# Head stacks in two 64-row halves, and maxima added by selection matmuls

**Profiler page.** The page is one execution under the profiler, slowest core; times in us unless marked ns, Lnnn a source line. Parts: engine busy times, 40 slices in busy tenths (PEclk is TensorE's granted clock), DMA queues, the critical chain, the costliest instruction groups (busy, mean ns, idle before and its releaser), DMA issues.

```text
span 510.8 us, 13011 instructions; the slowest of 8 cores (494.7 to 510.8 us)
## 1 busy us (share of the span) xinstructions
PE 383.2 (75%) x4828; PEld 309.4 (61%) x4828; DVE 280.7 (55%) x929; ACT 206.2 (40%) x519; POOL 101.2 (20%) x175
## 2 busy tenths in 40 slices
PE   1459776777686878878999999885678548977686
PEld 0337555556574656657998898554556426655566
DVE  6556665654566776774422434764754235666442
ACT  1214343353343453445555566242333403342244
POOL 7321133211211232110000110122311201132110
PEclk9999888899978996899999999998988866997779
DMA  5675664550656332200000220515320353453300
GB/s 143 88 117 106 124 97 99 102 196 15 82 95 53 47 59 40 35 4 2 1 2 5 29 31 13 54 24 45 37 31 2 27 37 34 49 46 39 33 2 21
DMA packets 59060, 26.35 MB, mean 52 GB/s; under 512 B 50215, under 2 KB 56488, under 8 KB 58920
## 3 DMA queue, kind: packets, MB, share of 16 engines
q1 hardware_dynamic: 59000, 25.54, 34.2%
HBM read 10.02 MB, written 0.26 MB: 20 GB/s over the span
## 4 chain that ended last, share of the span: by engine, by line
issue 78%; POOL 16%; PE 2%; DMA 2%; ACT 1%; SPq 0%; POOLq 0%; DVE 0%; ACTq 0%
POOL PARTS L426 5%; POOL RSTD L402 4%; POOL XB L418 4%; POOL PT L421 3%; DMA ROW<-rows 2%; PE OB L1040 1%; PE T L1027 1%; POOL GATE L413 1%; ACT PT L840 0%; PE OB L1007 0%; PE MB L1017 0%; ACT L840 0%; POOLq L417 0%; POOL CRSTD L406 0%; POOLq L147 0%
## 5 line engine op out<-in xcount | busy, mean ns | idle before, releaser
L792 ACT ACTIVATE PT<-T 77x512 f32<-77x512 f32 (+1 forms) x144 | 81.1, 592 | 111.9 <-PE T L986 110.0
L508 DVE TENSOR_REDUCE NEGM<-S 128x4 f32<-128x308 f32 (+1 forms) x144 | 83.0, 595 | 26.9 <-PE S L972 25.6
L972 PE MATMUL S<-QKS 125*128 125x128 bf16 (+1 forms) x576 | 54.3, 232 | 37.4 <-DMA QKS<-PARTS 35.4
L972 PEld LDWEIGHTS S<-QKS 125*128 125x128 bf16 x576 | 40.6, 112 | 54.9 <-DMA QKS<-PARTS 39.4
L402 POOL TENSOR_TENSOR RSTD<-VE,NHALF 128x1 f32<-128x1 f32 x55 | 30.1, 548 | 210.9 <-DVE VE L456 210.9
L986 PE MATMUL T<-QKS 128*128 128x128 bf16 (+1 forms) x576 | 57.6, 236 | 8.7 <-DMA QKS<-MT 5.3
L426 POOL TENSOR_TENSOR PARTS<-QK,PARTS 128x256 bf16<-128x256 f32 x36 | 24.1, 669 | 184.6 <-ACT PARTS L827 184.6
L515 DVE RECIPROCAL REC<-OB 128x128 f32<-128x128 f32 x36 | 34.5, 957 | 40.4 <-PE OB L1007 40.3
L799 ACT ACTIVATE XT<-A,COL 128x128 f32<-128x128 f32 x55 | 25.2, 458 | 74.2 <-PE A L917 74.1
L986 PEld LDWEIGHTS T<-QKS 128*128 128x128 bf16 (+1 forms) x576 | 42.9, 117 | 19.0 <-ACT PT L792 6.4
L917 PE MATMUL A<-TILE,XN 128*128 128x128 f32 x55 | 19.9, 361 | 42.9 <-DVE XN L462 39.8
(11 more groups left out here) (125 smaller groups left out, 550.0 us busy)
## 6 DMA issues: line engine op xcount, KB each, us to landing
QKS<-PARTS SPq DMA_DIRECT2D x216, 64.0 KB
W<-weights SPq DMA_DIRECT2D x14, 512.0 KB, 4.9
ROW<-rows SPq DMA_DIRECT2D x1, 896.0 KB, 8.6
W<-weights SPq DMA_DIRECT2D x3, 256.0 KB, 6.5
QKS<-QKS SPq DMA_DIRECT2D x1, 640.0 KB, 8.2
QKS<-MT SPq DMA_DIRECT2D x36, 12.0 KB
X<-x SPq DMA_DIRECT2D x1, 320.0 KB, 3.6
TILE<-tiles SPq DMA_DIRECT2D x1, 320.0 KB, 4.6
```

The source lines that it names most:

```text
L508: nc.vector.tensor_reduce(NEGM[:, it.n % 2, u:H:4], S_BANK[u % 2][:, 0:4 * it.keys].rearrange("p (h k) -> p h k", h=4), AX.X, ALU.max, neg ...
L792: nc.scalar.activation(PT[0:it.keys, it.n % 2, 4 * u:4 * u + 4, :].rearrange("p h s -> p (h s)"), T_BANK[u % 2][0:it.keys, :], ACT.Exp, sc ...
L972: last = nc.tensor.matmul(bank[:, i * it.keys:(i + 1) * it.keys], stack_of(it, h, 0, MAX_AT, S), stack_of(it, h, 1, MAX_AT, it.keys), star ...
```

**Starting point.**

| | us |
|---|---|
| median of 3 runs | 516.66 |
| lowest and highest run | 512.78, 516.74 |
| span of the profiled execution, slowest core | 510.8 |
| TensorE busy | 383.2 (75%) |
| VectorE busy | 280.7 (55%) |
| ScalarE busy | 206.2 (40%) |
| GpSimd busy | 101.2 (20%) |

**Computes.**

```python
scores = jnp.einsum('bid,bjd->bij', q, k) * SCALE      # per head, 8 elements deep
probs = jax.nn.softmax(scores, axis=2)
out = jnp.einsum('bij,bjd->bid', probs, v)
x = batch_to_heads(out) @ Wo + bo + x
```

**Modification.**

- A stack is cut in two halves of 64 partitions, one for the even and one for the odd heads. Partition r + 8 j holds product r; a product DMA writes 16 partitions, 8 apart, and the stack has 8 head places instead of 16. Each score matmul is 64 deep and reads one half.
- The q and k projections give the even heads' columns to the lower 64 partitions and the odd heads' to the upper 64: two matmuls of 64 strided weight columns each instead of one of 128. The q and k biases and the block router's weights are loaded in the new order by DMAs of their own.
- The maxima no longer go into the stack. Their turned parts stay in the tile MT, and each head gets a second matmul, with a constant selection matrix (PICK), which adds its three parts to the turned scores in PSUM. The seventh DMA is gone; TensorE waits for MT itself, after the first four turned score matmuls.
- At the start each stack is cleared by one memset of zeros, and PICK is built from the identity.

```diff
--- before.py
+++ after.py
@@ -27,10 +27,12 @@
 PRODUCTS = ((0, 0), (0, 1), (1, 0), (1, 1), (0, 2), (2, 0))
-ROWS = DH * len(PRODUCTS)
-MROWS = 3
-MAX_AT = 128 - MROWS
-ONE_ONE = 1 + 0x3F80 * 2.0 ** -23
+
+
+HALF = 64
+HH = H // 2
+STEP = 8
+MPART = 3
 STACKS = 4
...
@@ -160,6 +163,8 @@
         COL = sb("COL", [128, N_COLS])
         ROW = sb("ROW", [128, len(ROWS_BC), D])
         TILE = sb("TILE", [128, len(TILES), D])
+        BQK = sb("BQK", [128, len(QK_BIASES)])
+        RW1 = sb("RW1", [128, D])
         IDENT_B = sb("IDENT_B", [128, 128], BF16)
         MASK = sb("MASK", [128, 4, 128], BF16)
         NHALF = sb("NHALF", [128, 1])
@@ -191,13 +196,16 @@
         QK = sb("QK", [128, 2, 2, S])
         PARTS = sb("PARTS", [128, 2, 6, S], BF16)
-        QKS = sb("QKS", [128, STACKS, H, 2, S], BF16)
+        QKS = sb("QKS", [128, STACKS, HH, 2, S], BF16)
         V32 = sb("V32", [128, SLOTS, H, 4 * DH])
-        NEGM = sb("NEGM", [S, 2, H])
-        MRES = sb("MRES", [S, 2, H])
-        MPARTS = sb("MPARTS", [S, 2, MROWS, H], BF16)
-        MT = sb("MT", [MROWS * H, 2, S], BF16)
+        NEGM = sb("NEGM", [S, 2, 2, HH])
+        MRES = sb("MRES", [S, 2, 2, HH])
+        MPARTS = sb("MPARTS", [S, 2, 128], BF16)
+        MT = sb("MT", [128, 2, S], BF16)
+        PICK1 = sb("PICK1", [128, 2, HH])
+        PICK2 = sb("PICK2", [128, HH])
+        PICK = sb("PICK", [128, HH, 128], BF16)
         PT = sb("PT", [128, 2, H, S])
         REC = sb("REC", [D, S])
         AT = sb("AT", [D, S])
...
@@ -259,10 +264,11 @@
             return all_to("pv_done" if n < 0 or ITEMS[n].att else "y_psum", n)
         def clear_stack(engine, i):
-
-            for rows in (slice(32, 64), slice(64, 128)):
-                for which, value in ((0, 0.0), (1, ONE_ONE)):
-                    engine.memset(QKS[rows, i, :, which, :].bitcast(F32), value).then_inc(sem[f"stack_cleared{i}"], 1)
+            engine.memset(QKS[:, i, :, :, :].rearrange("p h w s -> p (h w s)").bitcast(F32), 0.0).then_inc(sem[f"stack_cleared{i}"], 1)
+
+        def qk_bias(c, it):
+            k = QK_BIASES.index(f"b{c}{it.layer}{it.letter}")
+            return BQK[:, k:k + 1]
         def col(name, k=0):
             c = COLS[name][0] + k
@@ -277,6 +283,9 @@
         def att_w(it, k):
             at0 = LAYER_AT[it.layer] + (ATT_COLS if it.kind == "cross" else 0) + k * D
             return W[:, at0:at0 + D]
+
+        def half_w(it, k, a):
+            return att_w(it, k)[:, a:D:2]
         def ff_w(it, c0, n):
             at0 = LAYER_AT[it.layer] + 2 * ATT_COLS + c0
@@ -316,6 +325,11 @@
             sp.dma_start(X[:, :, :], x.rearrange("b s d -> s b d")).then_inc(sem["x_loaded"], 16)
             sp.dma_start(TILE[:, 0:1, :], tiles[:, 0:1, :]).then_inc(sem["params_loaded"], 16)
             sp.dma_start(COL[:, :], cols).then_inc(sem["params_loaded"], 16)
+            b0 = COLS[QK_BIASES[0]][0]
+            for a in range(2):
+                sp.dma_start(BQK[a * HALF:(a + 1) * HALF, :],
+                             cols[:, b0:b0 + len(QK_BIASES)].rearrange("(d e a) c -> a d e c", d=DH, e=HH, a=2)[a])\
+                  .then_inc(sem["biases_loaded"], 16)
             pieces = []
             for i, (a, z) in enumerate(LOADS):
                 for c in range(a, z, LOAD_PIECE):
@@ -331,7 +345,7 @@
             def stack_product(it, r):
                 qa, kb = PRODUCTS[r]
                 kb += 3
-                sp.dma_start(QKS[DH * r:DH * (r + 1), it.turn % STACKS, :, :, :],
+                sp.dma_start(QKS[r:128:STEP, it.turn % STACKS, :, :, :],
                              PARTS[:, it.n % 2, qa:kb + 1:kb - qa, :]).then_inc(sem[f"stacked{it.turn % STACKS}"], 16)
             def stack_low(it):
@@ -343,17 +357,12 @@
             for n in STEPS:
                 cur, nxt, far = item(n), item(n + 1), item(n + 2)
                 new, old = AFTER.get(n - 1), item(n - 1)
-                if nxt and nxt.att:
-
-                    wait(sp, *all_to("mT_ready", nxt.n))
-                    sp.dma_start(QKS[MAX_AT:128, nxt.turn % STACKS, :, 0, :], MT[:, nxt.n % 2, :])\
-                      .then_inc(sem[f"m_stacked{nxt.turn % STACKS}"], 16)
                 if n >= -SLOTS + 3 and pieces:
                     load(*pieces.pop(0))
                 if held:
                     stack_low(held.pop())
                 if new and new.att:
-                    sp.wait_ge(sem[f"stack_cleared{new.turn % STACKS}"], 16 if new.turn % STACKS == 3 else 4)
+                    sp.wait_ge(sem[f"stack_cleared{new.turn % STACKS}"], 1)
                     if new.turn >= STACKS:
                         wait(sp, *all_to("st_psum", ATT_ITEMS[new.turn - STACKS].n))
@@ -367,12 +376,12 @@
                         held.append(new)
                     else:
                         stack_low(new)
-                if n == -SLOTS + 1:
-
-                    sp.wait_ge(sem["stack_cleared1"], 4)
-                    sp.dma_start(QKS[ROWS:128, 3, :, :, :], QKS[ROWS:128, 1, :, :, :]).then_inc(sem["stack_cleared3"], 16)
                 if n == -SLOTS + 3:
                     sp.dma_start(TILE[:, 1:, :], tiles[:, 1:, :]).then_inc(sem["tiles_loaded"], 16)
+                    for a in range(2):
+                        sp.dma_start(RW1[a * HALF:(a + 1) * HALF, :],
+                                     tiles[:, TILES.index("rw1"), :].rearrange("(d e a) f -> a d e f", d=DH, e=HH, a=2)[a])\
+                          .then_inc(sem["tiles_loaded"], 16)
                 if old and old.n not in AFTER and old.kind != "guide":
                     wait(sp, *x_done(old.n))
                     sp.dma_start(out[old.slot - 1], X[:, old.slot, :]).then_inc(sem["stored"], 16)
@@ -389,9 +398,9 @@
             for r in range(4):
                 nc.gpsimd.memset(ONES32[:, r, r * DH:(r + 1) * DH], 1.0).then_inc(sem["consts_set"], 1)
             pool.wait_ge(sem["consts_set"], 8)
-            for i in (1, 2):
+            for i in (1, 2, 3):
                 clear_stack(nc.gpsimd, i)
-                pool.wait_ge(sem[f"stack_cleared{i}"], 4)
+                pool.wait_ge(sem[f"stack_cleared{i}"], 1)
             for n in STEPS:
                 new = AFTER.get(n - 1)
@@ -437,6 +446,14 @@
             nc.vector.memset(V32[:, :, :, :], 0.0).then_inc(sem["v_cleared"], 1)
             dve.wait_ge(sem["params_loaded"], 32)
             nc.vector.tensor_copy(IDENT_B[:, :], tile("ident")).then_inc(sem["consts_copied"], 1)
+            nc.vector.memset(MPARTS[:, :, :].rearrange("s p c -> s (p c)").bitcast(F32), 0.0).then_inc(sem["m_cleared"], 1)
+            nc.vector.tensor_reduce(PICK1[:, :, :], tile("ident").rearrange("p (a k e) -> p a e k", a=2, k=8, e=HH)[:, :, :, 0:MPART],
+                                    AX.X, ALU.add).then_inc(sem["pick_steps"], 1)
+            dve.wait_ge(sem["pick_steps"], 1)
+            nc.vector.tensor_tensor(PICK2[:, :], PICK1[:, 0, :], PICK1[:, 1, :], ALU.add).then_inc(sem["pick_steps"], 1)
+            dve.wait_ge(sem["pick_steps"], 2)
+            nc.vector.tensor_copy(PICK[:, :, :], PICK2[:, :].unsqueeze(2).to_broadcast([128, HH, 128])).then_inc(sem["pick_steps"], 1)
+            dve.wait_ge(sem["m_cleared"], 1)
             dve.wait_ge(sem["consts_set"], 8)
             dve.wait_ge(sem["v_cleared"], 1)
@@ -481,31 +498,34 @@
             def split_maxima(it, k):
                 p = it.n % 2
+                negm, mres = NEGM[:, p, :, :], MRES[:, p, :, :]
+
+                def part(j):
+                    return MPARTS[:, p, :].rearrange("s (a k e) -> s a k e", a=2, k=8, e=HH)[:, :, j, :]
+
                 if k == 0:
                     wait(dve, *all_to("max_read", it.n))
                     wait(dve, *all_to("mT_psum", it.n - 2))
-                    nc.vector.tensor_copy(MPARTS[:, p, 0, :], NEGM[:, p, :]).then_inc(sem["m_split"], 1)
+                    nc.vector.tensor_copy(part(0), negm).then_inc(sem["m_split"], 1)
                 elif k == 1:
                     wait(dve, *at("m_split", it.n, 1))
-                    nc.vector.tensor_tensor(MRES[:, p, :], NEGM[:, p, :], MPARTS[:, p, 0, :], ALU.subtract).then_inc(sem["m_split"], 1)
+                    nc.vector.tensor_tensor(mres, negm, part(0), ALU.subtract).then_inc(sem["m_split"], 1)
                 elif k == 2:
                     wait(dve, *at("m_split", it.n, 2))
-                    nc.vector.tensor_copy(MPARTS[:, p, 1, :], MRES[:, p, :]).then_inc(sem["m_split"], 1)
+                    nc.vector.tensor_copy(part(1), mres).then_inc(sem["m_split"], 1)
                 else:
                     wait(dve, *at("m_split", it.n, 3))
-                    nc.vector.tensor_tensor(MPARTS[:, p, 2, :], MRES[:, p, :], MPARTS[:, p, 1, :], ALU.subtract)\
-                      .then_inc(sem["m_parts"], 1)
+                    nc.vector.tensor_tensor(part(2), mres, part(1), ALU.subtract).then_inc(sem["m_parts"], 1)
             def copy_maxima(it):
                 wait(dve, *all_to("mT_psum", it.n))
```

(63 more changed lines are left out.)

**Estimate beforehand.** The prediction saw TensorE waiting about 50 us of a 510.8 us span for data stacked by SyncE's DMAs. Its sum: 516.7 - 33 (waits) - 5 (clock) + 14 (selection matmuls) + 3 (projections) = 496 us, between 478 and 515.

**Outcome.** Change in run time: -3.3%.

The changed kernel takes 495.12 us (median of 4 runs, 494.12 to 498.22) against 516.18 us before: a ratio of 0.967, with a 95% interval of 0.960 to 0.973. The profiled execution has a span of 493.8 us on its slowest core; the cores run from 481.4 to 493.8 us.

What follows compares the result with a forecast made beforehand.

Steps and rivals of the forecast that it cites:

- The queue, and the waits behind it: TensorE waits about 50 us for data that queued SyncE DMAs stack; 30 to 35 us won, clock perhaps 5 more.
- The reason for the slow DMAs: Product DMAs with 8 output partitions seem to load half of 16 engines; 16 partitions give nearly twice the rate.
- The gain of the DMAs: At the stacking DMAs: 33 us of TensorE waits removed, and 5 us given back by the clock.
- The DMA of the maxima: Before the turned scores: this DMA and its round trip vanish, with 5.3 us of TensorE waits.
- The selection matmuls: 576 added on TensorE, about 33 us of work, partly hidden behind exponentials and waits; 14 us on the path.
- The projections in halves: Projections in two column halves with strided weights, taken as partly overlapping: 3 us added.

**Why the prediction had the right time, and which of its steps were wrong.**

**The main cause.** The kernel became faster since the DMAs that stack the products of q and k no longer write 8 partitions side by side. Before, a packet of 256 bytes took 36.6 ns on average; the six products of an item needed about 7 us of DMA time at 52 to 55 GB/s, arrived behind a queue, and TensorE waited 44.3 us for them. After, a packet takes 19.4 ns, a product lands 2.1 us after its issue, and those waits are 2.2 us. With the old kernel and the output partitions 16 apart instead of adjacent (and the stacks cleared by memsets to suit), the time was 472.1 us, 0.924 of before (interval 0.912 to 0.936). That is about 39 us of 516, more than the whole change gains.

The table takes the span of TensorE apart, as a mean of the 8 cores of each profiled execution, in us. Busy time at the lower clock level counts half as work; the other half is what the level added. This is an estimate, as not all of a matmul's time follows the clock.

| kernel | span | TensorE work, as at the full clock | added by the lower level | idle |
|---|---|---|---|---|
| before | 504.2 | 344.9 | 38.0 | 121.3 |
| before, output partitions 16 apart | 468.7 | 344.9 | 31.6 | 92.2 |
| before, with selection matmuls, partitions adjacent | 512.5 | 398.9 | 31.5 | 82.2 |
| the same, partitions 16 apart | 488.1 | 399.6 | 21.7 | 66.8 |
| changed | 486.9 | 378.3 | 35.9 | 72.8 |
| changed, without selection matmuls | 484.6 | 347.4 | 48.4 | 88.8 |
| the same, with the maxima by a DMA | 490.4 | 347.7 | 54.2 | 88.5 |
| the same, score matmuls of full depth | 465.0 | 347.8 | 27.4 | 89.9 |

**The queue, and the waits behind it: right.** The prediction took the late products for a queue of DMAs and expected 30 to 35 us of TensorE's waits to go, and up to 5 us of lower clock with them. With the output partitions alone the idle time fell by 29 us and the lower level's share by 6. Not every stretch at the lower level went: in that kernel the clock of 345 to 350 us is still 0.66, behind a wait of 2.2 us for VectorE and none for products.

**The reason for the slow DMAs: wrong.** The prediction said that an output of 8 partitions loads half of the 16 engines, and that 16 partitions would give nearly twice the rate. The number of engines did double, going by the completion packets: the trace has 1668 more, which is 216 product DMAs times 8, less 3 for each of the 36 DMAs of the maxima, plus 16 for each of four new DMAs, less 16 for one that went. But it isn't what made them fast. With 8 partitions and 8 completions, side by side, the packets took 37.9 ns and the kernel, with selection matmuls, 521 to 525 us; with 8 partitions and 8 completions, 16 apart, 19.8 ns and 496.6 us. The changed kernel, with 16 completions, has 19.4 ns and 495.1 us, no more. The share of 0.66 in that stretch, read as about half of the engines in use, is no count of engines: it adds up the packets' times, and reaches 0.77 at 344 to 345 us. An item's products are 1280 packets of 256 bytes and 128 of 512. At the mean times of each size that is, as an estimate, 7 us over 8 engines with adjacent partitions, under 4 us over 8 with partitions 16 apart, and 2 us over 16 in the changed kernel. The last two are less than the 4.3 us of issuing, so the engines beyond 8 have nothing left to win.

The slow packets come with several DMAs in a row. Counted in the trace of the kernel before, from the start of each burst (after more than 1 us without packets), the 256-byte packets took 18 ns in the first 0.6 us, at 96 GB/s, and 52 ns between 2 and 3 us, at 49 GB/s. With the partitions 16 apart they take 18 ns and 20 ns, and move 89 GB/s between 2 and 3 us.

The Trainium skill, in SBUF — State Buffer, under Door 1: The DMA port swizzle, says that a DMA's bandwidth depends on how many of the 16 SBUF ports its partitions reach, that four neighbouring partitions share a port, and that a port is worth 27.2 GB/s. By its table 8 adjacent partitions reach 2 ports, an estimate of 54 GB/s; the trace has 49 to 55 GB/s once a burst has lasted 2 us, but 96 GB/s in its first 0.6 us, so the figure holds here for the long burst alone. Eight partitions 16 apart reach 4 ports, the 16 of the changed kernel 8; that the first of these is enough for the full gain is what the runs show. At 64 KB for each 0.62 us of issuing, about 106 GB/s, no run here asks more of either. That the ports are the cause fits, but no run here shows ports. The same skill, in DMA: Bandwidth & Descriptors, under Why a DMA increments its semaphore by 16 and not by 1, has the number of engines as the largest up to 16 that divides the slowest dimension of both sides; the completion counts agree.

**The gain of the DMAs: right in size.** The prediction took 33 us for the waits and 5 for the clock, 38 together. The output partitions alone gave about 39. The DMA of the maxima was still there then, and the forecast had counted its waits among those 33 us; alone it is worth little: with half-depth scores and no selection matmuls the kernel took 498.0 us with that DMA and 493.3 and 494.7 us without it.

**The selection matmuls: the work right, its price on the path not.** Predicted were 33 us of work and 14 us on the path. In the changed kernel they are 31 us of work (378.3 against 347.4). Next to score matmuls of full depth they are 55 us (399.6 against 344.9), as they are 48 deep themselves and each group brings two changes of depth: the first of them starts 150 ns after the last score matmul, and the next score matmul 146 ns after the last of them, where 56 ns is the step within a group. There the time rose from 472.1 to 496.6 us, 24.5 us on the path. In the changed kernel leaving them out won 0 to 2 us (493.3 and 494.7 us against 495.1): 16 us of their work fell into time in which TensorE had been idle, and without them the lower level added 12 us more.

**The projections in halves: no cost.** Predicted were 3 us. The records of both projections took 36.7 us before and 34.9 after, twice as many at half the width.

**What the prediction put at nothing: score matmuls of half depth.** With halves, the maxima by DMA and no selection matmuls the kernel took 498.0 us at a clock of 0.862 to 0.891 on its cores; reading all 128 partitions instead, and nothing else changed, it took 470.3 us at 0.927 to 0.952. The work as at the full clock is the same, 347.7 and 347.8 us, and so is the idle time within 1.4; the lower level added 54.2 us and 27.4, and this is the difference. That the work is equal has two sides. Within a group a matmul of 128 columns starts 56 ns after the one before at either depth, at the full clock. Where depths of 128 and 64 meet, with 128 weight columns in both, it takes about 0.09 us more (0.31 to 0.32 us behind a mask matmul, not 0.22). Where scores in opposite halves alternate, they start 13 to 20 ns after each other and run side by side. In this layout gain and loss cancel, and the clock is left. In the other direction, the old layout with spread partitions went from 472.1 to about 507 us, and its time at the lower level from 68 to 132 us, when its score matmuls were cut to the same 64 rows; there nothing runs side by side, and some 11 us of work came on top. Why the clock falls at half depth, no run here shows.

So 496 us was met, but in part by luck. The change doubled the DMAs' output partitions and in the same line moved them apart; the prediction counted on the first, and the second gave the gain. The rest of the change took back 22 us (the difference of the ratios 0.967 and 0.924, times 516), where 17 were forecast. By the table, against the kernel with the spread partitions alone, it is 33 us more work and 4 more at the lower level, less 19 us of idle time that the work filled.

**Open.** Whether 16 adjacent partitions, over 16 engines, would be as slow as 8 wasn't tried. All kernels without selection matmuls at half depth, and the full-depth one with halves, had the exponentials at a thousandth of the scale. The changed kernel with that scale alone took 486.3 to 499.8 us, so an effect of some us can't be ruled out, and the 0 to 2 us for leaving out the selection matmuls are no finer than that. The 28 us come from two kernels that both have it. The second pair (472.1 and 507 us) differs in it too.

**What to carry to other kernels.**

Look at the time of a packet, not only at the share of busy DMA engines: when small packets take far longer late in a burst than at its start (here 52 ns against 18), ask where their output partitions lie before splitting, widening or dropping DMAs. A stride in the output of a DMA can be worth more than a new layout of the computation (here 0.924 of the time before against 0.967); try the one-line change first, by itself. And matmuls that use half the partitions are no shorter one by one. They gain where opposite halves alternate and lose where the depth changes, and here they cost 28 us by the granted clock: compare the clock as well as the busy time, and count the busy time at the lower level half before calling it work.

**What the runs showed of the hardware that was not expected.**

- A DMA of 256-byte packets into 8 adjacent partitions took 36.6 to 37.9 ns a packet, into 8 partitions 16 apart 19.8 to 20.2 ns, both with 8 completions; into 16 partitions 8 apart, with 16 completions, 19.4 ns. Into adjacent partitions the first 0.6 us of a burst ran at 18 ns a packet, the time from 2 to 3 us at 52 ns.
- With score matmuls 64 deep instead of 128 the mean granted clock fell from 0.937 to 0.879, and the time rose by 28 us, with the same instructions, columns and DMAs, and the same TensorE work as counted at the full clock (347.8 and 347.7 us).
- bf16 matmuls 64 deep in opposite halves of the partitions, alternating, started 13 to 20 ns after each other, where those in one half or of full depth started 56 ns after each other. A change between depths of 128 and 64, with 128 weight columns in both, took about 0.09 us more, either way.
- Eight fp32 records of projections, each with 64 weight columns instead of 128 and in other column halves, took no more time than four with 128: 34.9 against 36.7 us in all.
